# One cross-attention and mixture-of-experts layer on one core: inverse square roots on GpSimd, six hidden chunks of the first batch ahead of the router

## Chip, core and metric

The kernel runs on one core of one Trainium2 chip. The metric is the device time of one execution in microseconds (us), the median of three runs.

## The reference

Two batches of 256 tokens with 128 features attend to 512 context rows each, then go through a top-2 mixture of eight experts. Cut to what matters:

```python
x = x + softmax(layernorm(x) @ ctx.T * scale) @ ctx     # scale: rows of layernorm(x), every 64th token
n = layer_norm(x, g1, be1)
x = x + n + (n @ mix_w + mix_b)
n = layer_norm(x, g2, be2)
probs = softmax(n @ router_w)                            # 8 experts, the two largest kept
h = silu(n @ w1[e] + b1[e])                              # 128 -> 512
y = h @ w2[e] + b2[e]                                    # 512 -> 128
out = x + sum over e of combine[e] * y[e]
```

All is float32. The weights of the experts are 4 MB.

## The kernel before

The 512 tokens are four rows of tiles (T = 4) of 128 tokens, two per batch. Every engine has its own list of instructions, written out by hand, and waits on semaphores for the others.

The head. SyncE issues all loads in one queue (lines 216 to 232): the rows for the scale, x, the context of both batches (line 220), the constants, the expert weights. TensorE first runs products of zeros that keep its clock up (`keep_warm`, line 830). VectorE makes the statistics of the layer norms. An inverse square root is a chain of seven dependent small instructions on VectorE (`seed`, `squares`, `ratios`, `quadratics`, `second_factor`, `finish`, lines 450 to 482), which are listed between other work where there is any (lines 515 to 535 and 677 to 732). There are six places: one for the scale rows, one for the first norm of x, and then for each batch one of two values per token (norm after attention and the norm with be1) and one of the second norm. Attention goes row by row: scores, row maximum (`row_max`), exponential on ScalarE (`softmax`), turned probabilities (`turn_probs`, `half_pT`), product with the context (`attend`) and x1 (`attended`). Then x1 is turned (`turn_x1`) and multiplied with the prepared mixing weights (`mix`), giving x2 (`make_zb`, `make_x2`), whose normalised rows are u2 (`make_u2`). u2 is turned (`turn_u2`) into n2T, of which n2h is the high part in a short format and n2l the rest (`n2_low`, line 652).

The experts. A product in full precision is three passes of TensorE (`three_passes`, lines 968 to 972): high with high, low with high, high with low. The 32 chunks (eight experts of four, 128 hidden features each) are numbered n. `hidden(n)` makes a chunk for all 512 tokens, ScalarE applies SiLU (line 413), ScalarE or, for chunks 0 and 1, VectorE (line 767) makes its high half `hidh` (line 420), and VectorE makes the low half `hidl` by a subtraction (line 773). `project(n)` multiplies it with the second weights, six chunks later (LAG = 6). Chunks 0 to 3 are made in halves, batch 0 first (`early_hidden`). The weights too are split in high (casts on ScalarE and VectorE) and low (`first_low` and `second_low` on GpSimd, lines 265 and 269). The last expert runs unsplit (line 1024). There are four buffers of hid, hidh and hidl, so ScalarE's SiLU n waits for low half n-4 and its high half for projection n-4.

The router. `logits` are made on TensorE per batch, the largest by `route_top`, exponentials on ScalarE (line 405), then ScalarE loads another table for SiLU. VectorE picks the two largest (`route_largest`, `route_pick`, `route_weights`, lines 739 to 757), the weights are turned on TensorE, written to memory and read back spread over all partitions (lines 234 to 238), and `weigh` applies them to each expert's result. VectorE's list there:

```python
            route_largest()
            route_pick()
            route_weights()
            route_turned()
            for n in range(LAST):
                low_part(n)
                if n % FC == 3 and n // FC + ACT_HIGH < E:
                    first_high(n // FC + ACT_HIGH)
```

and GpSimd's, from the second pair of u2 on: first_low(2), second_low(1), first_low(3), four sums for the residual (line 274), second_low(2), second_low(3), then the weights of experts 4 to 7 and the accumulation (line 303).

## Time and profile before

| | us |
|---|---|
| median of three runs | 81.07 (80.95 to 81.21) |
| profiled execution | 80.94 |
| its span, first to last instruction | 79.2 |
| TensorE busy | 71.5 |
| VectorE busy | 68.0 |
| ScalarE busy | 52.8 |
| GpSimd busy | 35.3 |

The profile is one execution. Times count from the start of its span. PE is TensorE's matmul, PEld its weight load, DVE is VectorE, ACT ScalarE, POOL GpSimd, SP SyncE. Matmuls overlap, so their durations are longer than the distance between two. In windows PEclk is the clock granted to TensorE as a share of full speed. "released by" in square brackets is what ended the engine's idle time before an instruction. Several instructions of one line stand in one row with their count, and the duration is then that of the whole stretch. Some tiles share a name in the rows: hid is called probs, u2 is called qn.

### The profile page before, as it was taken

The numbers are of one execution on the slowest core, as the hardware profiler recorded it, in microseconds if no ns is written. First come the engines' busy times: TensorE is split into PE (matmuls) and PEld (weight loads), VectorE is DVE, ScalarE is ACT, GpSimd is POOL, SyncE is SP. The second block draws the span as 40 slices with busy tenths as digits, with TensorE's granted clock in tenths as the row PEclk, the third lists the DMA queues.
The fourth block names the chain that finished last, engine by engine and source line by source line (L and its number), as shares of the span: only waits on it lengthen the run. The fifth ranks groups of instructions, "written<-read, shape, count | busy, mean of one in ns | idle before, by whom it ended". The sixth has DMA issues, their size and how long they took to land.

```text
span 79.2 us, 1262 instructions
## 1 busy us (share of the span) xinstructions
PE 71.5 (90%) x349; PEld 54.2 (68%) x350; DVE 68.0 (86%) x203; ACT 52.8 (67%) x114; POOL 35.3 (45%) x35
## 2 busy tenths in 40 slices
PE   4999999998924999968999999999999999999960
PEld 1333647996602799717888888888888888889950
DVE  2899889589999967699999999999999999973570
ACT  6107879656304999938997969989669979980000
POOL 5007256620000499980590870029935918077000
PEclk9999999999999858999999999999999999999999
DMA  0686879999900000005984000000000000000004
GB/s 2 161 248 171 186 216 343 351 330 333 282 24 0 0 4 0 0 8 143 326 297 162 0 4 8 0 0 0 0 0 0 0 0 0 0 0 8 0 6 126
DMA packets 9234, 7.40 MB, mean 93 GB/s; under 512 B 696, under 2 KB 7308, under 8 KB 9228
## 3 DMA queue, kind: packets, MB, share of 16 engines
q1 hardware_dynamic: 9228, 7.32, 30.6%
q8 instruction: 3, 0.05, 0.3%
q14 instruction: 3, 0.02, 0.1%
HBM read 7.04 MB, written 0.28 MB: 93 GB/s over the span
## 4 chain that ended last, share of the span: by engine, by line
PE 82%; DVE 13%; issue 1%; DVEq 0%
PE bank L968 18%; PE bank L972 18%; PE bank L969 17%; PE bank L833 8%; PE bank L837 7%; PE bank L1024 5%; PE bank L875 4%; PE bank L898 3%; DVE hidl L773 2%; PE bank L961 2%; DVE hidh L767 1%; DVE stats L632 1%; DVE x L569 1%; DVE x L627 1%; DVE zb L618 1%
## 5 line engine op out<-in xcount | busy, mean ns | idle before, releaser
L773 DVE TENSOR_TENSOR hidl<-probs,hidh 128x512 fp32r<-128x512 f32 x28 | 27.7, 1031 | 0.1
L413 ACT ACTIVATE probs<-bank,const_cols 128x512 f32<-128x512 f32 x32 | 21.7, 690 | 5.3 <-DVE hidl L773 5.1
L265 POOL TENSOR_TENSOR w1l<-w1s,w1h 128x512 fp32r<-128x512 f32 x8 | 11.3, 1416 | 18.1 <-DVE qn L636 9.9
L420 ACT CAST hidh<-probs 128x512 fp32r<-128x512 f32 x26 | 16.1, 617 | 0.7 <-PE bank L972 0.7
L968 PE MATMUL bank<-n2h,w1h 128*128 128x512 f32 (+1 forms) x36 | 14.2, 394 | 0.0
L303 POOL TENSOR_TENSOR pT<-pT 128x512 f32<-128x512 f32 x5 | 8.6, 1718 | 12.5 <-DVE pT L784 12.4
L969 PE MATMUL bank<-n2h,w1l 128*128 128x512 f32 (+1 forms) x36 | 13.8, 384 | 0.0
L972 PE MATMUL bank<-n2l,w1h 128*128 128x512 f32 (+1 forms) x36 | 13.8, 382 | 0.0
L972 PE MATMUL bank<-hidl,w2h 128*128 128x512 f32 x28 | 11.0, 393 | 0.9 <-DVE hidl L773 0.9
L968 PE MATMUL bank<-hidh,w2h 128*128 128x512 f32 x28 | 11.1, 397 | 0.1
L969 PE MATMUL bank<-hidh,w2l 128*128 128x512 f32 x28 | 11.0, 393 | 0.0
L269 POOL TENSOR_TENSOR w2l<-w2s,w2h 128x512 fp32r<-128x512 f32 x7 | 10.6, 1514 | 0.9 <-DVE w2h L490 0.9
L833 PE MATMUL bank<-zeros 128*128 128x512 bf16 x22 | 7.9, 513 | 1.2 <-DVE zeros L492 1.2
L972 PEld LDWEIGHTS bank<-n2l,w1h 128*128 128x128 f32 x36 | 7.4, 204 | 1.3
L968 PEld LDWEIGHTS bank<-n2h,w1h 128*128 128x128 f32 x36 | 7.3, 204 | 1.2
L969 PEld LDWEIGHTS bank<-n2h,w1l 128*128 128x128 f32 x36 | 7.3, 204 | 1.0
L972 PEld LDWEIGHTS bank<-hidl,w2h 128*128 128x128 f32 x28 | 5.3, 188 | 2.5 <-DVE hidl L773 1.3
L784 DVE SCALAR_TENSOR_TENSOR pT<-bank,const_cols,weight_all 128x512 f32<-128x512 f32 x7 | 5.2, 741 | 1.6 <-PE bank L972 1.6
L968 PEld LDWEIGHTS bank<-hidh,w2h 128*128 128x128 f32 x28 | 5.2, 187 | 1.7 <-POOL w2l L269 0.6
L969 PEld LDWEIGHTS bank<-hidh,w2l 128*128 128x128 f32 x28 | 5.3, 188 | 1.1
L833 PEld LDWEIGHTS bank<-zeros 128*128 128x128 bf16 x23 | 2.6, 121 | 4.2 <-issue 2.2
L837 PE MATMUL bank<-ident,qn 128*128 128x128 f32 x8 | 2.1, 301 | 2.4 <-DVE qn L636 2.4
(121 smaller groups left out, 111.7 us busy)
## 6 DMA issues: line engine op xcount, KB each, us to landing
w1s<-in_L_ffn_w_dram SPq DMA_DIRECT2D x8, 256.0 KB, 6.1
w2s<-in_L_ffn_w_dram SPq DMA_DIRECT2D x8, 256.0 KB, 6.1
weight_all<-weight_rows SPq DMA_DIRECT2D x7, 256.0 KB, 4.9
kv<-in_ctx_dram SPq DMA_DIRECT2D x2, 256.0 KB, 3.4
xs<-in_x_dram SPq DMA_DIRECT2D x2, 128.0 KB, 2.2
out_dram<-result SPq DMA_DIRECT2D x2, 128.0 KB, 1.8
mixw<-in_L_ffn_mix_w_dram SPq DMA_DIRECT2D x1, 64.0 KB, 1.8
mixb<-in_L_ffn_mix_b_dram SPq DMA_DIRECT2D x1, 64.0 KB, 3.4
```

Of the source, the lines that this page charges most:

```text
L265: nc.gpsimd.tensor_tensor(w1l[:, e], w1s[:, e], w1h[:, e].bitcast(F32), ALU.subtract).then_inc(w1l_ready, 1)
L269: nc.gpsimd.tensor_tensor(w2l[:, e], w2s[:, e], w2h[:, e].bitcast(F32), ALU.subtract).then_inc(w2l_ready, 1)
L303: nc.gpsimd.tensor_tensor(acc, acc if e > 1 else y_part[:, 0], y_part[:, e % 2], ALU.add).then_inc(acc_ready, 1)
L413: nc.scalar.activation(hid[:, n % H_BUFS], chunk_ps(n)[:], ACT.Silu, bias=const_cols[:, n:n + 1]).then_inc(hid_ready, 1)
L420: nc.scalar.copy(hidh[:, n % H_BUFS], hid[:, n % H_BUFS]).then_inc(hidh_ready, 1)
L773: nc.vector.tensor_tensor(hidl[:, n % H_BUFS], hid[:, n % H_BUFS], hidh[:, n % H_BUFS].bitcast(F32), ALU.subtract).then_inc(hidl_ready, 1)
L784: nc.vector.scalar_tensor_tensor(out=y_part[:, e % 2], in0=y_ps[e % Y_BANKS][:], scalar=const_cols[:, bias:bias + 1], in1=weight_all[:, e] ...
L833: nc.tensor.matmul(warm_ps[:], zeros[:, 0:P], zeros[:], start=True, stop=True)
L837: return nc.tensor.transpose(dst[:, n * P:(n + 1) * P], src, ident[:])
L968: nc.tensor.matmul(ps, high, moving_high, start=start, stop=False)
L969: nc.tensor.matmul(ps, low, moving_high, start=False, stop=False)
L972: return nc.tensor.matmul(ps, high, moving_low, start=False, stop=stop)
```

## The change

1. Each inverse square root becomes a variance on VectorE and one power of -0.5 on GpSimd. The second norm has statistics of its own, so that its list can be written apart.
2. The first context load is issued by ScalarE.
3. The turn of x1 of batch 0 and its mix products are listed before the last attention product. The first pair is taken through its second norm before the fourth row's attention is added to x.
4. The high part of n2 comes from a second turn in PSUM (VectorE), no longer from n2T.
5. Six chunks of batch 0 are made early instead of four, then batch 1 of the same; the logits of all tokens come after that. Banks are dealt out anew.
6. The routing follows low half 3 on VectorE, its turn low half 5; GpSimd waits for four low halves before its third first_low. The number of warm products changes.

The diff, cut:

```diff
-    LAST_B2_AT = 13
-    WEIGH_LAG = 10
-    WARM_START = 10
-    WARM_KEYS = 2
-    WARM_NORMS = 8
+    LAST_B2_AT = 15
+    WEIGH_LAG = 11
+    FIRST_ALONE = 4
+    ROUTE_AT = 3
+    ROUTE_TURNED_AT = 5
+    EARLY = 6
+    WARM_START = 7
+    WARM_KEYS = 3
+    WARM_NORMS = 4
     WARM_INPUTS = 3
+    WARM_SECOND = 8
...
+            pool.wait_ge(minus_half_set, 1)
+            pool.wait_ge(var_rows_ready, 1)
+            nc.gpsimd.tensor_tensor(rstd0[:, rows], var_eps[:, rows], minus_half[:, 0:1], ALU.pow).then_inc(rstd_rows_ready, 1)
+            for b in range(B):
+                pool.wait_ge(var0_ready, b + 1)
+                nc.gpsimd.tensor_tensor(rstd0[:, pair(b)], var_eps[:, pair(b)], minus_half[:, 0:TB], ALU.pow).then_inc(rstd0_ready, 1)
...
+            rstd1_of(0)
+            rstd2_of(0)
+            rstd1_of(1)
+            rstd2_of(1)
             pool.wait_ge(u2_dve, T - 1)
             first_low(2)
             second_low(1)
+            pool.wait_ge(hidl_ready, FIRST_ALONE)
             first_low(3)
+            second_low(2)
             for i in range(T):
                 residual(i)
-            second_low(2)
             second_low(3)
...
+            act.dma_start(kv[:, 0], kv_tok[0]).then_inc(kv_in[0], 16)
...
+            turned_n2(0)
             first_high(3)
             second_high(2)
+            shifted(0)
+            shifted(1)
             second_high(3)
+            turned_n2(1)
+            shifted(2)
+            shifted(3)
...
+            def n2_high(b):
+                dve.wait_ge(u2_tp, b + 1)
+                nc.vector.tensor_scalar(n2h[:, tok(b)], n2h_ps[b][:, 0:S], const_cols[:, G2], const_cols[:, BE2], ALU.mult,
+                                        ALU.add).then_inc(n2h_ready, 1)
...
             attended(1)
             x1_stats(1)
+            aggregate(0)
+            variances1(0)
             recip_sum(3)
             attended(2)
             x1_stats(2)
+            make_zb(0)
+            make_zb(1)
+            shift1_of(0)
+            make_x2(0)
+            make_x2(1)
+            x2_stats(0)
+            x2_stats(1)
+            aggregate(0, second)
+            variances2(0)
             attended(3)
             x1_stats(3)
+            aggregate(1)
+            variances1(1)
+            dve.wait_ge(rstd2_ready, 1)
+            shift(shift2, rstd2[:, pair(0)], 0, shift2_ready, second)
+            make_u2(0)
+            make_zb(2)
+            make_zb(3)
+            n2_high(0)
+            make_x2(2)
+            make_x2(3)
+            n2_low(0)
+            x2_stats(2)
+            x2_stats(3)
             shift1_of(1)
+            aggregate(1, second)
+            variances2(1)
             make_u2(2)
             make_u2(3)
+            n2_high(1)
             n2_low(1)
+            route_top()
...
-            route_largest()
-            route_pick()
-            route_weights()
-            route_turned()
             for n in range(LAST):
                 low_part(n)
+                if n == ROUTE_AT:
+                    route_largest()
+                    route_pick()
+                    route_weights()
+                if n == ROUTE_TURNED_AT:
+                    route_turned()
...
             attend(1)
+            turn_x1(0)
             prepare_mix()
             turn_probs(3)
+            turn_x1(1)
             attend(2)
+            mix(0)
+            mix(1)
             attend(3)
-            turn_x1(0)
-            turn_x1(1)
-            mix(0)
             turn_x1(2)
-            mix(1)
             turn_x1(3)
             mix(2)
             mix(3)
...
             turn_u2(0)
             keep_warm(WARM_INPUTS)
-            logits(0)
+            for n in range(EARLY):
+                early_hidden(n, 0)
+            keep_warm(WARM_SECOND, warm_second_ps)
             turn_u2(1)
-            for n in range(2):
-                early_hidden(n, 0)
-            logits(1)
-            for n in range(2, H_BANKS):
-                early_hidden(n, 0)
-            for n in range(H_BANKS):
+            keep_warm(2 * WARM_INPUTS, warm_second_ps)
+            for n in range(EARLY):
                 early_hidden(n, 1)
-            for n in range(H_BANKS, NCH):
+            logits()
+            for n in range(EARLY, NCH):
                 hidden(n)
-                if n == H_BANKS:
-                    turn_weights()
                 if n >= LAG:
                     project(n - LAG)
+                if n == EARLY + 3:
+                    turn_weights()
```

## Rows read from the trace of the kernel before

**Rows 1.** The page: busy time by engine, and the last chain's share by engine.
```profile
PE 71.5 (90%) x349; PEld 54.2 (68%) x350; DVE 68.0 (86%) x203; ACT 52.8 (67%) x114; POOL 35.3 (45%) x35
...
PE 82%; DVE 13%; issue 1%; DVEq 0%
```

**Rows 2.** Chain of waits in order of time: start us, us, what.
```profile
35.90 0.50 PE bank L972
...
50.03 0.23 PE bank L972
```

**Rows 3.** Busy time of each engine in two us of the expert phase.
```profile
56.00:58.00 2.00, 2.00 (x11) 1.61 (x10) 2.00 (x2) 1.47 (x3) 2.00 (x2) 1.00 0.00 0
```

**Rows 4.** VectorE's low halves, line 773: duration ns min/median/max.
```profile
L773 DVE TENSOR_TENSOR hidl<-probs,hidh x28: 674/684/1797, 34.2 to 69.5; 128x512 fp32r<-128x512 f32 x28
```

**Rows 5.** Timeline of VectorE from the first high half: start us, us, what.
```profile
33.01 1.16 DVE L767 CAST hidh<-probs 128x512 fp32r<-128x512 f32 x1
34.20 1.65 DVE L773 TENSOR_TENSOR hidl<-probs,hidh 128x512 fp32r<-128x512 f32 x1
35.77 0.41 DVE L767 CAST hidh<-probs 128x512 fp32r<-128x512 f32 x1
36.22 1.90 DVE L773 TENSOR_TENSOR hidl<-probs,hidh 128x512 fp32r<-128x512 f32 x3
...
38.70 4.71 DVE L773 TENSOR_TENSOR hidl<-probs,hidh 128x512 fp32r<-128x512 f32 x4
...
44.00 4.09 DVE L773 TENSOR_TENSOR hidl<-probs,hidh 128x512 fp32r<-128x512 f32 x3
```

**Rows 6.** Timeline of GpSimd in the expert phase.
```profile
30.89 1.74 POOL L274 TENSOR_TENSOR resid<-x1s,x 128x128 f32<-128x128 f32 x4
32.59 2.71 POOL L269 TENSOR_TENSOR w2l<-w2s,w2h 128x512 fp32r<-128x512 f32 x2
38.53 1.42 POOL L265 TENSOR_TENSOR w1l<-w1s,w1h 128x512 fp32r<-128x512 f32 x1 [3.23 <-DVE w1h L486]
```

**Rows 7.** Timeline of SyncE's issues: the two context loads.
```profile
2.15 1.02 SPq L220 DMA_DIRECT2D kv<-in_ctx_dram  x2
```

**Rows 8.** Timeline of GpSimd in the head.
```profile
0.27 0.10 POOL L1075 MEMSET const-float32-1.0<- 128x1 f32 x1
...
6.39 1.35 POOL L257 TENSOR_SCALAR kvs<-kv,scale_cols 128x128 f32<-128x128 f32 x2 [4.30 <-DMA kv<-in_ctx_dram]
...
9.74 1.27 POOL L265 TENSOR_TENSOR w1l<-w1s,w1h 128x512 fp32r<-128x512 f32 x1 [1.58 <-DVE w1h L486]
```

**Rows 9.** Timeline of VectorE: last norm, from its variance to both rows scaled.
```profile
24.61 0.16 DVE L600 TENSOR_SCALAR var_eps<-meanvar 128x2 f32<-128x2 f32 x1
...
26.14 0.60 DVE L636 TENSOR_SCALAR qn<-x,meanvar,rstd 128x128 f32<-128x128 f32 x2
```

**Rows 10.** Timeline of ScalarE: second normed half's route to the first SiLU.
```profile
29.02 0.26 ACT L405 ACTIVATE gate<-bank,negtop 128x8 f32<-128x8 f32 x1
...
30.13 1.28 ACT L413 ACT_TABLE_LOAD   x1
```

**Rows 11.** Timeline of ScalarE: the first four SiLUs and the first high half.
```profile
31.43 2.42 ACT L413 ACTIVATE probs<-bank,const_cols 128x512 f32<-128x512 f32 x4
33.73 0.63 ACT L420 CAST hidh<-probs 128x512 fp32r<-128x512 f32 x1
```

**Rows 12.** Timeline of VectorE: the routing.
```profile
30.14 0.38 DVE L742 MAX8 top<-gate 128x8 f32<-128x8 f32 x4 [0.36 <-ACT gate L405]
...
30.65 0.31 DVE L745 COPY wanted<-top 128x8 f32<-128x8 f32 x1
...
31.92 0.34 DVE L756 TENSOR_TENSOR weight<-picked,gate_rec 128x32 f32<-128x32 f32 x1
```

**Rows 13.** Windows: TensorE idle, then its clock (third number from the end).
```profile
22.50:24.50 2.00, 0.00 (x0) 0.00 (x0) 2.00 (x17) 0.03 (x1) 0.00 (x0) 1.00 0.03 7
...
27.00:30.00 3.00, 3.00 (x16) 3.00 (x16) 2.01 (x6) 3.00 (x14) 3.00 (x3) 0.50 0.01 3
```

More of the change, by code:

```diff
@@ L208, in chunk_ps @@
             return more_hid_ps.get(n, hid_ps[n % H_BANKS])
+        rows = slice(T, T + 1)
+        norm1 = [slice(b * 2 * TB, (b + 1) * 2 * TB) for b in range(B)]
+        norm2 = [slice(2 * T + b * TB, 2 * T + (b + 1) * TB) for b in range(B)]
+        second = T + 1
         def pair(b):
@@ L496, in _ @@
             step(nc.vector.memset(meanvar[:], 1.0))
-            rows, norm0 = slice(T, T + 1), slice(0, T)
+            nc.vector.memset(minus_half[:], -0.5).then_inc(minus_half_set, 1)
             def x_stats(i):
@@ L574, in x1_stats, with aggregate @@
                 step(nc.vector.bn_stats(stats[:, i], x1[:, i]))
-            norm1 = [slice(b * 2 * TB, (b + 1) * 2 * TB) for b in range(B)]
-            norm2 = [slice(2 * T + b * TB, 2 * T + (b + 1) * TB) for b in range(B)]
-            def aggregate(c, b):
+            def aggregate(b, first=0):
                 settle()
-                for i in range(b * TB, (b + 1) * TB):
+                for i in range(first + b * TB, first + (b + 1) * TB):
                     step(nc.vector.bn_aggr(meanvar[:, i], stats[:, i]))
-                last_step[c.start] = steps[0]
@@ L602, in shift @@
-            def shift(dst, rstd, b, done):
-                nc.vector.scalar_tensor_tensor(out=dst[:, pair(b)], in0=meanvar[:, pair(b), 0], scalar=-1.0, in1=rstd,
+                settle()
+                nc.vector.tensor_scalar(var_eps[:, c.start:c.start + TB], meanvar[:, pair(b), 1], 1.0 + EPS, EPS * EPS,
+                                        ALU.mult, ALU.add).then_inc(var1_ready, 1)
+                nc.vector.tensor_scalar(var_eps[:, c.start + TB:c.stop], meanvar[:, pair(b), 1], EPS, None,
+                                        ALU.add).then_inc(var1_ready, 1)
@@ new lines, in variances2, with shift @@
+            def variances2(b):
+                settle()
+                nc.vector.tensor_scalar(var_eps[:, norm2[b]], meanvar[:, second + b * TB:second + (b + 1) * TB, 1], EPS, None,
+                                        ALU.add).then_inc(var2_ready, 1)
+            def shift(dst, rstd, b, done, first=0):
+                nc.vector.scalar_tensor_tensor(out=dst[:, pair(b)], in0=meanvar[:, first + b * TB:first + (b + 1) * TB, 0],
+                                               scalar=-1.0, in1=rstd,
@@ L671, in _ @@
             attended(0)
+            x1_stats(0)
             half_pT(2)
@@ L950, in turn_u2, with logits @@
                     last = turn(n2T_ps[b], k, u2[:, i])
+                    if b == 0:
+                        last = turn(n2h_ps[b], k, u2[:, i])
                 last.then_inc(u2_tp, 1)
[L953 to L962 removed]
+            def logits():
+                pe.wait_ge(routw_in, 16)
+                pe.wait_ge(n2T_ready, B)
+                for i in range(T):
+                    last = nc.tensor.matmul(logit_ps[:, i * E:(i + 1) * E], n2T[:, i * P:(i + 1) * P], routw[:], start=True,
+                                            stop=True)
                 last.then_inc(logit_ready, 1)
```

259 lines of the change are left out of this document (70 added, 189 removed).

## Prediction, before the result was known

> **What bounds the kernel now.** I read the page first, then the chain of waits in order of time, then the timelines of VectorE and GpSimd over the expert phase, and last the head. TensorE is busy 90% of the span and holds 82% of the last chain, VectorE is busy 86% [rows 1]. The chain shows where it turns [rows 2]: the first projection's last pass (against the low half of chunk 0) runs at 35.90 and ends at 36.40, and from there each 128x512 pass follows the last after 0.23 us without a gap. A chunk is six passes, three hidden and three projecting, so 1.38 us. What remains after 36.40 is fixed work, and the end is 36.40 plus that, as long as nobody starves TensorE.
>
> The reader should see that VectorE is nearly a second bound. Between 36 and 70 us it is never idle; in one stretch as in the others it is busy 2.00 of 2.00 us, with GpSimd busy too [rows 3]. It makes the low half of each chunk, which takes 0.68 us at best and 1.80 at worst [rows 4]. The worst ones are explained by GpSimd. GpSimd's two subtractions of 32.59 to 35.30 [rows 6] meet VectorE's first cast, 1.16 us where the next one takes 0.41, and its first low half, 1.65 us and done at 35.85 [rows 5]. A GpSimd tensor operation takes 1.27 us alone [rows 8]; cast and low half end about 0.2 and 0.55 us after a GpSimd operation does. So I read the two as taking turns: a 128x512 subtraction on GpSimd holds VectorE up by some 1.2 us if VectorE runs an operation with SBUF operands of this kind.
> The Trainium skill states it in GPSIMD Engine Reference, section 8 (key points): the two share SBUF interfaces, and instructions of VectorE contend that have two SBUF inputs or run in a two-port mode. The trace agrees, 0.68 against 1.80. If the rule did not hold for what is moved, only VectorE's own added work would count, and the sum below would end near 81.1 (the second rival) in place of 84.6.
>
> VectorE's lead: low half k is needed when the third pass of projection k starts, at 36.17 + 1.384k, from which k=10 gives 50.0, where the chain indeed has such a pass [rows 2]. Low halves 1 to 3 end at 38.12, 4 to 7 at 43.41, 8 to 10 at 48.09 [rows 5]. The lead is about 2 us at k=3 (40.3 less 38.1) and 1.9 at k=10.
>
> **The change, part by part.**
> (a) *Loads and start.* SyncE issues the two context loads from 2.15, 0.51 us each [rows 7]; the first now goes out on ScalarE's queue, so the second is issued 0.51 earlier. It landed at 6.39 and GpSimd's two scalings of it (1.35 us) gate the second batch's keys [rows 8]. With the first load out of the way it may land earlier still. Bounds: 0.5 (issue only) and 1.3 (until the queries bind). I take 0.85, as the two loads followed each other before and the second moved its data behind the first. Seven warm products at the start in place of ten free TensorE earlier for the scale's turn; the second batch's keys stay the later of the two gates, so that adds nothing. If they did not, the bound of 1.3 covers it. Everything behind moves by the 0.85, as the weights of the first experts are issued 0.51 earlier too.
> (b) *The power.* No row shows one. The nearest small GpSimd instruction is a 128x1 memset of 0.10, a 128x512 subtraction takes 1.27 [rows 8]. I take 0.35, nearer the low end, since it has 1 to 4 elements per partition; with hand-overs about 0.5. VectorE's seven-step chains go, some 0.15 a step. Six are used. Those of the first two norms and of the second norm's first pair are covered by batch norm statistics and attention rows on VectorE; two are bare (first and second norm of the second pair), so 1.3 in place of 0.35 costs 1.9, and 0.10 gives back 0.5. In the last norm, from the variance at 24.61 to the first scaled row at 26.14 took 1.53 [rows 9]; now 0.16+0.5+0.05, so 0.8 less. The other small steps (28 instructions in four chains) mostly filled gaps.
> (c) *Head on VectorE and ScalarE.* Listing the new order with the same durations, still without (a): the first pair is scaled near 21.8 instead of 24.7, the second near 26.0 instead of 26.74 [rows 9]. The tail of that list in my estimate: VectorE's high half waits for both turned rows of the first pair until 22.7 and takes 0.5, two x2 rows 0.5, the low half 0.35, two statistics and a shift 0.5, aggregates and variance 0.5, hand-over and power 0.45, and the two scaled rows 0.6 [rows 9], which end at 26.0. The second gains less because its mix products wait for the fourth attention row, listed after the first pair's second norm, and because two normed halves are made ahead of its statistics.
> (d) *TensorE up to the router.* Six half chunks of batch 0 (18 passes of 256 columns, 0.115 each at the pace of [rows 2]) end near 26.0, eight warm products of 256 columns near 26.8, then the turn, the high half by VectorE until 27.7, the full half by ScalarE until 28.3, the low half (held by GpSimd's two subtractions, which begin when the second pair is scaled) until 28.9, and 16 passes of batch 1 until 30.75. Only then come the logits (0.6) and the largest logit (0.2). The first gate started at 29.02 and the table load at 30.13, so gates take 1.1, and the load 1.28 [rows 10]. The first SiLU: 30.75+0.6+0.2+1.1+1.3 = 34.0, less (a) 33.15. It was at 31.43 [rows 11]; putting the logits behind six chunks costs it 1.7 us.
> (e) *First low half.* The routing (30.14 to 32.26 [rows 12]) no longer stands ahead of it and GpSimd is kept quiet: 33.15 + 0.69 (SiLU) + 0.41 + 0.68 = 34.98 with hand-overs, against 35.85. Hidden chunks 0 to 6 are done by then in both kernels, so the first projection ends near 35.3 instead of 36.4: gain 1.1.
> (f) *Where the routing and GpSimd's work go.* Low halves 1 to 3 now follow ScalarE's high halves, which come after four SiLUs (2.42 us, then 0.63 [rows 11]), and take 2.9 us instead of 2.27: 0.65 later. After low half 3 VectorE has the routing, two casts and low halves 4 to 7; GpSimd, let go at the same moment, has five 128x512 subtractions (first low 3, second low 2 and 3, and then the two of expert 4, which alone were there before [rows 6]) and four residual sums (1.74 [rows 6]). Copy and products of the routing read SBUF and wait for GpSimd as the rest: the copy took 0.31 and the last product 0.34 [rows 12]. In turns: 5 x 1.27 + 1.74 + four low halves at 0.58 + two casts at 0.34 + 0.4 for the routing's own such operations = 11.5, less 0.4 for overlap; it was 5.3 (38.12 to 43.41 [rows 5]). So 5.8 more. Nothing there hides it: VectorE has no idle time after 36 us, and before the change this work stood ahead of low half 0, where TensorE had six chunks of its own to make. Who waits: the projections for low halves 4 to 10, ScalarE's SiLU n for low half n-4, TensorE for the turned weights (0.2), and GpSimd's queue as a whole, in which the accumulations stand last.
>
> **Sum.** Low half 10 ends at 48.09 - 0.87 + 0.65 + 5.8 = 53.7. TensorE needed it at 50.0, so projection 10 comes 3.7 later than before, and the 17 that follow have their old pace. TensorE's own view: 1.1 earlier at the start, 0.2 for the weights' turn, about 4.6 of stalls at projections 4 to 10. The later move of the weighing and of the last bias sums shifts VectorE's work past that, at no cost; the weights' broadcast starts some 10 us later and lands before the first weighing, as that waits for low half 11. The profiled execution took 80.94 (span 79.2), 0.13 under the median of 81.07: 80.94 + 3.7 = 84.6, and I say 84.6.
>
> **Rivals.**
> *The head's gain stays (80.2, chance 0.19).* The moved work would fit VectorE's lead and the gaps in which it waits for the high halves. Then only (e) and the turn of the weights count: 81.07 - 1.1 + 0.2 = 80.2. For it: VectorE leads by 2 us at k=3, the later low halves run at 0.6 wherever GpSimd is quiet, and the head may gain more than I list. Against it: 6.5 us of added work (0.65 and 5.8) against 2 us of lead. It decides from the point where the added work is under 2.7 us (0.87 gained plus 1.9 of lead) and falls below.
> *They cancel (81.1, chance 0.08).* GpSimd's operations would cost VectorE nothing and only its own added work counts, routing 2.1 and 0.65: low half 10 ends at 48.09 - 0.87 + 2.75 = 50.0, which is when it was needed before.
> *The clock falls again (86.2, chance 0.12).* TensorE stood idle from 22.50 to 24.50 and ran at half clock, 1.2 GHz, from 27 to 30 [rows 13]. If the wait for the fourth row (some 1.5 us of idleness near 19) does the same, half chunks take 0.21 and the first SiLU comes 1.5 us later: 84.6+1.6. The shorter idle time speaks against it.
> *The power is slow, at 1.3 us or more (86.5, chance 0.07).*
> That the powers would not run on GpSimd as one instruction each belongs here too: more of them would stand in the same two bare places.
> The forecast itself has 0.54.
>
> **The numbers.** Likeliest 84.6, its own range 83 to 86 from (a) and (b). Faster 0.19, same 0.08, slower 0.73 (0.54 + 0.12 + 0.07); 0.3% is about what a measurement of this kernel can tell. The range reaches down into the cases with small added work, to 80.1, and up to 86.9 for clock and power.
>
> **What would show it.** Right: a first SiLU later than 31.43 while low half 0 ends before 35.85; low halves 4 to 7 spread over some 11 us beside GpSimd; TensorE waiting for line 773's successor at projections 4 to 10. Wrong: a gapless chain of passes from the first projection on, with VectorE's low halves unhindered; or a first SiLU before 31 us, which would mean that I have the head too long.

## The result, and the profile after

The changed kernel takes 88.67 us (median of 4 runs, 88.48 to 89.78) against 81.06 (80.95 to 81.21) for the kernel before in the same comparison. The ratio is 1.0966, 95% interval 1.0873 to 1.1058. The forecast was 84.6 with a range to 86.9. The sign was right, but the change costs 7.6 us and not 3.5, so the forecast has less than half of the loss. The profiled run of the changed kernel took 88.48, with a span of 86.4 beside 79.2 before. The ratios leave out runs more than 1.5% above the fastest of the same kernel; the medians count every run.

The page of the changed kernel, busy time and then the last chain's shares:

```profile
PE 73.5 (85%) x366; PEld 54.1 (63%) x366; DVE 65.2 (75%) x156; ACT 52.8 (61%) x114; POOL 40.6 (47%) x42
...
PE 42%; DVE 26%; POOL 10%; ACT 7%; issue 7%; DMA 3%; SPq 0%; DVEq 0%; ACTq 0%; POOLq 0%
```

Against [rows 1], VectorE has less to do (68.0 to 65.2), and yet it holds twice the share of the chain. GpSimd, which held none, holds 10%. No engine became the bound: several now wait for one another in turn.

VectorE's timeline of the changed kernel, the head and the stretch that answers to [rows 5, 9, 12]:

```profile
22.65 0.61 DVE L588 SCALAR_TENSOR_TENSOR zb<-x,rstd,mix_const 128x128 f32<-128x128 f32 x2 [0.90 <-POOL rstd L295]
...
26.26 0.60 DVE L606 TENSOR_SCALAR qn<-x,meanvar,rstd 128x128 f32<-128x128 f32 x2 [0.81 <-POOL rstd L299]
27.87 0.54 DVE L612 TENSOR_SCALAR n2h<-bank,const_cols 128x256 fp32r<-128x256 f32 x1 [1.01 <-PE bank L781]
29.18 0.54 DVE L618 TENSOR_TENSOR n2l<-n2T,n2h 128x256 fp32r<-128x256 f32 x1 [0.76 <-ACT n2T L418]
32.71 0.19 DVE L624 TENSOR_REDUCE negtop<-bank 128x4 f32<-128x32 f32 x1 [2.99 <-PE bank L903]
36.14 0.43 DVE L709 CAST hidh<-probs 128x512 fp32r<-128x512 f32 x1 [3.23 <-ACT probs L446]
36.60 0.69 DVE L715 TENSOR_TENSOR hidl<-probs,hidh 128x512 fp32r<-128x512 f32 x1
...
37.66 1.41 DVE L715 TENSOR_TENSOR hidl<-probs,hidh 128x512 fp32r<-128x512 f32 x2
39.48 0.69 DVE L715 TENSOR_TENSOR hidl<-probs,hidh 128x512 fp32r<-128x512 f32 x1 [0.41 <-ACT hidh L453]
...
40.59 0.98 DVE L687 COPY wanted<-top 128x8 f32<-128x8 f32 x1
...
44.44 2.64 DVE L715 TENSOR_TENSOR hidl<-probs,hidh 128x512 fp32r<-128x512 f32 x2
...
47.20 3.28 DVE L715 TENSOR_TENSOR hidl<-probs,hidh 128x512 fp32r<-128x512 f32 x2
```

There are two things to see. First, VectorE stands idle for 2.99 and 3.23 us ahead of the first cast, where it used to do the routing. Second, from low half 3 (done at 40.17) to low half 7 (50.48) it needs 10.3 us where it needed 5.3.

GpSimd's timeline of the changed kernel:

```profile
2.96 0.58 POOL L258 TENSOR_TENSOR rstd<-var_eps,minus_half 128x1 f32<-128x1 f32 x1 [0.86 <-DVE var_eps L497]
5.08 0.71 POOL L261 TENSOR_TENSOR rstd<-var_eps,minus_half 128x2 f32<-128x2 f32 x1 [1.54 <-DVE var_eps L508]
5.96 0.91 POOL L261 TENSOR_TENSOR rstd<-var_eps,minus_half 128x2 f32<-128x2 f32 x1 [0.17 <-DVE var_eps L508]
6.71 1.26 POOL L266 TENSOR_SCALAR kvs<-kv,scale_cols 128x128 f32<-128x128 f32 x2
...
21.51 1.11 POOL L295 TENSOR_TENSOR rstd<-var_eps,minus_half 128x4 f32<-128x4 f32 x1 [0.43 <-DVE var_eps L563]
...
40.25 1.29 POOL L274 TENSOR_TENSOR w1l<-w1s,w1h 128x512 fp32r<-128x512 f32 x1 [10.81 <-DVE hidl L715]
41.51 1.30 POOL L278 TENSOR_TENSOR w2l<-w2s,w2h 128x512 fp32r<-128x512 f32 x1
42.76 2.07 POOL L283 TENSOR_TENSOR resid<-x1s,x 128x128 f32<-128x128 f32 x4
44.80 1.74 POOL L278 TENSOR_TENSOR w2l<-w2s,w2h 128x512 fp32r<-128x512 f32 x1
46.49 1.75 POOL L274 TENSOR_TENSOR w1l<-w1s,w1h 128x512 fp32r<-128x512 f32 x1
48.20 1.73 POOL L278 TENSOR_TENSOR w2l<-w2s,w2h 128x512 fp32r<-128x512 f32 x1
```

A power takes 0.58 for one element per partition, 0.70 to 0.91 for two and 1.04 to 1.11 for four. The third power starts at 5.96, because its x rows come late (the two loads of x took 2.8 and 3.2 us to land, before 2.2 and 2.3), and the second context's scaling waits behind it until 6.71, where it used to start at 6.39 [rows 8]. Then GpSimd waits 10.81 us and lets everything go at once.

TensorE's timeline of the changed kernel, and behind it ScalarE's, which answers to [rows 10, 11]:

```profile
26.57 1.05 PE L777 MATMUL bank<-zeros 128*128 128x256 bf16 x8
27.45 0.38 PE L781 MATMUL bank<-ident,qn 128*128 128x128 f32 x2
...
31.72 0.95 PE L903 MATMUL bank<-routw,n2T 128*128 128x8 f32 x8
...
37.70 0.63 PE L914 MATMUL bank<-hidl,w2h 128*128 128x512 f32 x1
...
42.81 0.40 PE L914 MATMUL bank<-hidl,w2h 128*128 128x512 f32 x1
...
56.10 0.40 PE L914 MATMUL bank<-hidl,w2h 128*128 128x512 f32 x1
```

```profile
28.51 0.57 ACT L418 ACTIVATE n2T<-bank,const_cols 128x256 f32<-128x256 f32 x1 [2.70 <-DVE n2h L612]
...
32.99 0.27 ACT L438 ACTIVATE gate<-bank,negtop 128x8 f32<-128x8 f32 x1 [3.34 <-DVE negtop L624]
...
34.12 1.28 ACT L446 ACT_TABLE_LOAD   x1
35.42 2.43 ACT L446 ACTIVATE probs<-bank,const_cols 128x512 f32<-128x512 f32 x4
```

The second pair's rows were ready at 26.86, and their turn runs at 27.45, behind the eight warm products. The normed halves are read from one bank one after the other (VectorE 27.87, ScalarE 28.51). The logits stand behind all the half chunks. The first SiLU comes at 35.42, 4.0 later than in [rows 11].

Windows of the changed kernel (the last three columns are the granted clock, DMA share and GB/s):

```profile
34.00:36.40 2.40, 0.00 (x0) 0.00 (x0) 0.26 (x1) 2.37 (x5) 0.00 (x0) 0.98 0.01 3
36.40:38.00 1.60, 1.29 (x3) 0.89 (x4) 1.53 (x4) 1.60 (x4) 0.00 (x0) 0.50 0.00 0
```

TensorE stands idle while it waits for the first SiLU and its cast, and then it is granted half of its clock, 1.2 GHz, so the first passes follow one another after 0.43 us instead of 0.23.

TensorE's waits from 36 us on (what it waited for, total us, times, longest), also of the changed kernel:

```profile
PE bank L910 <- DVE hidh L709: 3.2, 1, 3.2
PE bank L914 <- DVE hidl L715: 1.4, 2, 0.7
PE bank L910 <- POOL w1l L274: 0.5, 1, 0.5
```

The third pass of projection k, read from TensorE's timeline of both kernels, tells how the delay builds up. Projection 0 runs at 37.70, 1.8 later than before (35.90 [rows 2]). Projection 3 (42.81) is 2.6 later after the half clock, projection 8 (52.90) 5.8, and projection 10 (56.10) 6.2, as it stands here in the kernel before:

```profile
49.87 0.39 PE L972 MATMUL bank<-hidl,w2h 128*128 128x512 f32 x1
```

Until projection 21 the delay grows by only 0.2 more. At projection 22 it grows by 0.7, of which 0.5 is the wait for GpSimd's low weights. The span ends 7.2 later.

### The profile page after: what moved, and what is told of

Its sections match the earlier page's. It is cut to its first block, busy times and chain, and to the rows that moved or that the text cites. A ratio compares the mean times of both kernels' runs of the same rounds, so it can differ in the third digit from the quotient of the medians.

```text
span 86.4 us, 1262 instructions
## 1 busy us (share of the span) xinstructions
PE 73.5 (85%) x366; PEld 54.1 (63%) x366; DVE 65.2 (75%) x156; ACT 52.8 (61%) x114; POOL 40.6 (47%) x42
## 4 chain that ended last, share of the span: by engine, by line
PE 42%; DVE 26%; POOL 10%; ACT 7%; issue 7%; DMA 3%; SPq 0%; DVEq 0%; ACTq 0%; POOLq 0%
PE bank L914 10%; DVE hidl L715 9%; PE bank L910 9%; PE bank L911 8%; PE bank L972 4%; PE bank L819 4%; DMA xs<-in_x_dram 3%; PE bank L781 3%; POOL pT L328 3%; POOL rstd L295 3%; ACT probs L446 2%; PE bank L842 2%; POOL w1l L274 2%; POOL rstd L261 2%; ACT hidh L453 1%
## 5 line engine op out<-in xcount | busy, mean ns | idle before, releaser
L715 DVE TENSOR_TENSOR hidl<-probs,hidh 128x512 fp32r<-128x512 f32 x28 | 29.1, 1077 | 0.8 <-ACT hidh L453 0.7
L328 POOL TENSOR_TENSOR pT<-pT 128x512 f32<-128x512 f32 x5 | 7.9, 1573 | 13.9 <-DVE pT L726 13.7
L914 PE MATMUL bank<-hidl,w2h 128*128 128x512 f32 x28 | 12.1, 431 | 1.5 <-DVE hidl L715 1.4
L777 PE MATMUL bank<-zeros 128*128 128x512 bf16 (+1 forms) x31 | 8.2, 408 | 1.2 <-DVE zeros L481 1.2
L777 PEld LDWEIGHTS bank<-zeros 128*128 128x128 bf16 x31 | 3.1, 110 | 3.4 <-issue 1.7
L842 PE MATMUL bank<-kv,pT 128*128 128x128 f32 x32 | 4.2, 275 | 0.0
```

The lines of the kernel that those rows point to most:

```text
L328: nc.gpsimd.tensor_tensor(acc, acc if e > 1 else y_part[:, 0], y_part[:, e % 2], ALU.add).then_inc(acc_ready, 1)
L715: nc.vector.tensor_tensor(hidl[:, n % H_BUFS], hid[:, n % H_BUFS], hidh[:, n % H_BUFS].bitcast(F32), ALU.subtract).then_inc(hidl_ready, 1)
L777: nc.tensor.matmul(spare, zeros[:, 0:P], zeros[:, 0:spare.shape[1]], start=True, stop=True)
L842: last = nc.tensor.matmul(attn_ps[i][:, 0:D], pT[:, i, j * P:(j + 1) * P], kv[:, i // TB, j], start=(j == 0), stop=(j == KC - 1))
L914: return nc.tensor.matmul(ps, high, moving_low, start=False, stop=stop)
```

## The experiments

All ratios are to the kernel before, timed on the same chip.

**The powers in the changed kernel.** All four lines of power subtract instead, so the norms scale by other values.

```diff
-nc.gpsimd.tensor_tensor(rstd1[:, norm1[b]], ..., ALU.pow)
+nc.gpsimd.tensor_tensor(rstd1[:, norm1[b]], ..., ALU.subtract)
```

> The six powers are replaced by a subtraction of the same shape, so that the norms (and all behind them) have other values; nothing else changes. Theory A (the head's slow powers are a part, the rest is VectorE's and GpSimd's work moved behind low half 3): the two bare powers of 1.11 and 0.70 us fall to about 0.2 each, and GpSimd's scaling of the context comes some 0.5 to 1 earlier, so about 2 us less than 88.67: 86.5. Theory B (the power alone is the loss): near 81.

It took 88.21 (1.083 [1.0748, 1.0913]). GpSimd's small operations fell to 0.19 to 0.30 and the second pair's rows came 0.66 earlier (their scaling started at 25.60), but their turn came at 27.28 instead of 27.45, behind the half chunks and warm products, and the first SiLU at 35.18. The medians differ by 0.46, and the intervals of the two ratios overlap. Both theories missed: the power hardly counts while TensorE's own list stands ahead of the turn.

**GpSimd not held back.**

```diff
-            pool.wait_ge(hidl_ready, FIRST_ALONE)
```

> GpSimd no longer waits for four low halves; all else as in the changed kernel. Theory A: its three subtractions and four residual sums run between 29.4 and about 35.7, before the first high half at 36.1, and leave VectorE's stretch from low half 3 to 7 (10.3 us): 3 us less, 85.5. Theory C (the wait shelters the first low halves, and the load costs the same wherever it runs): no gain, or slower by up to 1 us, 88.5 to 89.7.

It took 86.84 (1.0659 [1.0596, 1.0723]). The stretch from low half 3 to 7 took 7.2 instead of 10.3, although TensorE fell to half clock from 22 to 25.5 in that run and the first SiLU came at 36.14. The hold is worth 1.8 in the medians and 3.1 points of the ratio. TensorE lost 3.6 us between projections 3 and 10 of the changed kernel, and here 0.2, but as it was also at half clock until 42 us, it asked for the low halves later.

**Routing back ahead of the first low half.**

```diff
-                if n == ROUTE_AT:
-                    route_largest(); route_pick(); route_weights()
...
+            route_largest(); route_pick(); route_weights()
             weighing = {e * FC + WEIGH_LAG: e for e in range(E - 1)}
```

> Largest, pick and weights are listed ahead of low half 0; the turn of the weights stays behind low half 5. Theory A: the gates are ready at 34.1, and the 2.1 us of routing run beside the table load and the first SiLU, ending about when the first high half starts (36.1), so it costs at most 0.2 there and takes 2 to 3 us off the stretch behind low half 3: 86. Theory B: no change, 88.7. Against both: if GpSimd's turns fill the same time anyway, under 1 us.

It took 88.16 (1.0842 [1.0766, 1.0917]), less gain than expected. In the profiled run (88.63) TensorE was at half clock from 22 to 25.5, and the first SiLU came 1.15 later, at 36.57. Low halves 4 to 7 did come closer (41.32 to 47.39, 6.1), but GpSimd's queued passes only moved on to the next four, which took 8.9 where the changed kernel has 5.3, and low half 11 ended at 56.24 instead of 55.76. Taking one of the two parts out of the stretch moves the collision instead of ending it.

**Logits ahead of the second batch's half chunks.**

```diff
+            logits()
             for n in range(EARLY):
                 early_hidden(n, 1)
-            logits()
```

> The logits are listed ahead of the six half chunks of batch 1 instead of behind them. Theory A: they run at about 29.1 in place of 31.7, the first SiLU comes about 2.2 earlier, and the end with it, less what TensorE loses: 86.7. Theory D (the first SiLU is not what sets the end, the load behind it is): under 0.5 us, 88.3 or more.

It took 86.79 (1.0692 [1.0629, 1.0756]), as theory A had it. The first SiLU came at 33.95, although TensorE was at half clock from 22 to 25.5 ahead of it. This run also parts the late start from the work behind it. Low half 0 ends at 35.82 and projection 0 runs at 35.87, both as in the kernel before, and yet projection 10 comes 4.7 later than there and the span ends 5.7 later.

**The power alone in the kernel before.** VectorE's seven-step chains go and GpSimd takes the powers; no order is changed. The cut shows one of the six.

```diff
-            seed(norm1[0]); squares(...); ratios(...); quadratics(...); second_factor(...); finish(...)
+            nc.gpsimd.tensor_tensor(rstd1[:, norm1[b]], var_eps[:, norm1[b]], minus_half[:], ALU.pow)
```

> The kernel before, with the six inverse square roots as one GpSimd power each and no other move (order, banks, router and GpSimd's weights as before). A power takes 0.58 to 1.11 us by the trace of the changed kernel; the chain of VectorE it replaces took 1.53 with variance and hand-over in the last norm, so that 0.5 us is won there, and 28 small instructions go elsewhere. Theory A (the loss is in the order, not in the powers): 80.2 to 81.2. Theory B (the powers are the loss): 84 or more.

It took 80.11 (0.9831 [0.9762, 0.99]): faster than the kernel before, and the lowest ratio here. VectorE's timeline of that kernel:

```profile
24.58 0.60 DVE L643 TENSOR_SCALAR qn<-x,meanvar,rstd 128x128 f32<-128x128 f32 x2 [0.81 <-POOL rstd L302]
...
31.26 1.15 DVE L739 TENSOR_TENSOR weight<-picked,gate_rec 128x32 f32<-128x32 f32 x1
...
33.00 0.90 DVE L750 CAST hidh<-probs 128x512 fp32r<-128x512 f32 x1
33.94 0.69 DVE L756 TENSOR_TENSOR hidl<-probs,hidh 128x512 fp32r<-128x512 f32 x1
...
37.48 4.69 DVE L756 TENSOR_TENSOR hidl<-probs,hidh 128x512 fp32r<-128x512 f32 x4
```

Even with the bare wait of 0.81, both rows are scaled at 25.18 instead of 26.74 [rows 9], and low halves 4 to 7 end at 42.17, 1.2 earlier. TensorE had its full clock throughout this run and half clock from 27 to 30 in the kernel before [rows 13], but that is not the gain: the rows are 1.56 ahead before that, and the runs of the kernel before whose mean granted clock was 0.996 or more took 80.95 to 81.59 in the same comparison.

**GpSimd held back alone, in the kernel before.**

```diff
             second_low(1)
+            pool.wait_ge(hidl_ready, 4)
             first_low(3)
+            second_low(2)
             for i in range(T):
                 residual(i)
-            second_low(2)
             second_low(3)
```

> The kernel before, with GpSimd made to wait for four low halves before its third first_low, and its list from there in the order of the changed kernel; nothing else. Theory A: the first high and low half run free of GpSimd (1.7 us earlier), then 5.7 us of GpSimd's turns come on top of VectorE's saturated stretch, which has 1.4 to 2 us of lead: about 2 us slower, 83. Theory C (sheltering the first low halves wins): 79.5.

It took 83.3 (1.0222 [1.0142, 1.0301]). The first low half ends at 33.91 instead of 35.85, as hoped for, and low half 10 at 49.63 instead of 48.09. Projection 0 comes 1.7 earlier, projection 12 is 0.2 later and the end 1.4 later. Holding GpSimd back speeds the first operations up and pays with the next ones.

**The first context load on ScalarE's queue alone, in the kernel before.**

```diff
-            for b in range(B):
-                sp.dma_start(kv[:, b], kv_tok[b]).then_inc(kv_in[b], 16)
+            sp.dma_start(kv[:, 1], kv_tok[1]).then_inc(kv_in[1], 16)
...
+            act.dma_start(kv[:, 0], kv_tok[0]).then_inc(kv_in[0], 16)
```

> The kernel before, with the first context load issued by ScalarE as in the changed kernel. Theory A (the second load's issue comes 0.51 earlier and gates the second batch's keys): 0.4 to 0.9 us faster, 80.2 to 80.7. Rival (the memory traffic delays x by as much): no change, 81.1.

The median was 83.91 (81.72 to 85.63). There is no ratio, as only the fastest run is within the 1.5%, but that one too is above all seven of the kernel before (80.95 to 81.59). VectorE's timeline, from a run of 83.83, shows one cause:

```profile
5.33 0.29 DVE L504 BATCH_NORM_STATS2 stats<-xs 128x6 f32<-128x128 f32 x1 [0.60 <-DMA xs<-in_x_dram]
5.54 0.14 DVE L481 SCALAR_TENSOR_TENSOR rstd<-quad_a,quad_b 128x1 f32<-128x1 f32 x1
...
5.80 0.32 DVE L523 TENSOR_SCALAR qrows<-xrows,meanvar,rstd 8x128 f32<-8x128 f32 x1
```

In the kernel before, the third row of statistics starts at 4.03. Here it waits for its x rows until 5.33, and the last step of the scale's own chain is listed behind it. The loads of x and of the context now run at the same time, the two loads of x taking 2.8 and 3.7 us to land instead of 2.2 and 2.3. The Trainium skill says so in Trainium Kernel Development and Optimization, Key Constraints: transfers issued from different engines' queues run on the same 16 DMA engines and interleave, so a second queue saves issue time only. The trace agrees.

The first attention row of that run came 2.9 late (17.26 and not 14.37). The first scaled row of x came 1.6 late, and the way from there took 1.3 more, in which TensorE was at half clock from 9.5 to 12.9 us. How much of the 83.91 is the queue's and how much the clock's is not shown.

**The three orders undone together, in the changed kernel** (e2, e3 and e4 at once).

> The changed kernel with three of its moves undone together: GpSimd does not wait for low halves, largest, pick and weights ahead of low half 0, logits ahead of batch 1's six half chunks. Theory A: 2.0 to 2.4 from the logits, 3.1 from GpSimd (as the stretch from low half 3 to 7 gave in the single run), and now 1.5 from the routing, since GpSimd no longer fills that time: 82. If the three overlap (one bound behind all): 84.5.

It took 83.28 (1.0166 [1.009, 1.0243]). By the ratios the three take 8.0 points away together, where e2, e3 and e4 took 3.1, 1.2 and 2.7 one by one, 7.0 in sum. The parts may hold each other up a little, but with intervals of 0.6 to 0.9 points to each side that is not shown.

**On top of that: the queue put back** (the edit of e7 reversed, e9), **a shorter list ahead of the second turn** (e10), **and both** (e11).

```diff
-    EARLY = 6
+    EARLY = 4
-    WARM_SECOND = 8
+    WARM_SECOND = 0
```

> This is the version with the three undone parts (logits ahead of batch 1's half chunks, GpSimd not held back, the routing's vector work ahead of the first low half; 83.28 measured) in which the first context load is issued by SyncE again. Theory A: the other queue only moves the wait. It brings the context 0.85 earlier, but the x rows that share the DMA engines with it land up to 0.9 later (second pair's statistics at 4.91 where the kernel before has its third row at 4.03), so the second pair's power runs at 5.96 and holds GpSimd's context scaling until 6.71. Undoing it then leaves the time within 0.5: 82.8 to 83.8. Rival B, step (a) of the prediction: the move is worth 0.85 on the head of the chain, so undoing it costs it: 84.1. Rival C: it costs as it did in the kernel before (83.91 to 81.17), so undoing it gains 1.5 or more: under 82.

> The version with the three undone parts, with four chunks' halves instead of six listed ahead of the second turn, and without the eight warm products behind them. Theory A: the second batch's turn stood behind TensorE's own list: at 29.04 in the version with three undone, 27.45 in the changed kernel, though the last u2 row was there 0.6 earlier. Two half chunks are 6 x 0.115 = 0.69 and eight warm products 0.88, so the turn comes as soon as u2(3) is there, at most 1.5 earlier, and the first SiLU with it; with the lists behind unchanged the time is 83.3 - 1.2 = 82.1 (81.5 to 82.6). Rival B: the idle TensorE ahead of the turn lets the clock fall, and the chain is where it was: 83 or more, with half clock between 27 and 31. Rival C: the six chunks themselves were worth something later (two chunks fewer done ahead): 83.5 to 84.

> Both edits at once (first context load on SyncE again; four half chunks and no warm products ahead of the second turn). Theory A adds them: 81.6 to 82.4. Were the rest of the change free (the power is a gain of 1.0 by itself), this would reach 80.2; theory A says that it does not, as the order of the second norm (pair by pair, with n2's high half made twice) stays. Rival B (clock) 83 or more.

They took 83.07 (1.0245 [1.0175, 1.0314]; fastest run 81.75), 82.22 (1.0082 [1.0041, 1.0123]) and 81.81 (1.0012 [0.9964, 1.0061]). With the load back on SyncE the first attention row comes at 13.72, with it on ScalarE's queue at 14.00 in the changed kernel and 14.17 in e10; the kernel before had 14.37. So the head's gain is not the queue's, which takes 0.3 to 0.5 of it away. As e9's time stands beside e8's within the spread of both, that is shown by the stage and not by the total. The shorter list brings the first SiLU to 32.59, and with the queue put back to 32.12, from 32.70 in e9. The two together reach the kernel before, not more.

**The routing alone moved, in the kernel before.** The turned weights need a bank of their own for it.

```diff
-        weightT_ps = bank[0]
+        weightT_ps = bank[4]
...
-            route_largest(); route_pick(); route_weights(); route_turned()
...
                 low_part(n)
+                if n == 3:
+                    route_largest(); route_pick(); route_weights()
+                if n == 5:
+                    route_turned()
...
```

> The kernel before with the routing alone moved: largest, pick and weights behind the fourth low half, the weights' turn behind the fourth full chunk after the early ones, their copy behind the sixth low half, the weighing one step later. Theory A: the vector work of the routing (3.1 with its steps) lay in the wait for the first SiLU and now lies in the chain of low halves, and GpSimd's passes stretch it: the first low half ends 0.9 earlier (35.0), the eighth 2 later, and the time is 81.1 + 2 = 83.1 (82.3 to 84). Rival B: the low halves have slack behind them, as TensorE works through full chunks meanwhile: 81.1 within 0.4. Rival C: the earlier first low half is worth its 0.9: 80.2.

It took 82.37 (1.0137 [1.0089, 1.0186]), at the low end of theory A. The first low half ends at 34.57 instead of 35.85, but low half 7 at 45.12 instead of 43.41. TensorE was at half clock from 26 to 33 in it, and in the kernel before from 27 to 30. That is not what costs: projections 0 and 3 still come 0.2 and 0.3 earlier than before, and between projections 3 and 6 TensorE, at full clock, loses 1.2.

**Powers made cheap in e11's version, and its two readings swapped.** The first edit is that of e1 again, with the same other norms. The second:

```diff
-                if b > 0:
-                    act.wait_ge(n2h_ready, b + 1)
...
                 dve.wait_ge(u2_tp, b + 1)
+                if b > 0:
+                    dve.wait_ge(n2T_ready, b + 1)
```

> The version of e11 with each power replaced by a subtraction of the same operands, so that the norms scale by other values. Theory A: with the second turn no longer behind TensorE's list, the powers' length counts: a subtraction takes 0.19 to 0.30 where the power takes 0.70 to 1.11, VectorE's waits of 0.90 and 0.81 fall to some 0.2 each, the second pair's u2 comes 1.2 earlier, and the first SiLU with it (32.12 to 30.9). Time 81.5 - 1.1 = 80.4 (80.0 to 80.8). Rival B, from the run of the changed kernel with the same substitution (0.46 gained): something else follows directly behind, 81.0 to 81.4.

> The version of e11 in which the second batch's turned u2 is read for the logits first (ScalarE, n2T) and for the high half second (VectorE, n2h), the other way round than in the change. Theory A: n2T came at 27.64 instead of 27.0, so the logits start at 27.7 instead of 28.35, the first SiLU at 31.5, and the time falls by 0.6: 80.9 (80.5 to 81.2). Rival B: the first SiLU comes earlier, but the first low half does not, as VectorE's routing (30.84 to 33.1 in e11) sets it and GpSimd slows it: 81.5 within 0.3.

The cheap powers gave a median of 83.05 without a ratio; the fastest run took 81.23, beside 81.15 for the fastest of e11. The swap gave 81.93 (1.0046 [1.0002, 1.0091]; fastest 81.18). So neither gained anything, as rival B had it both times, and the timelines show how. VectorE in e11, then in e13:

```profile
32.81 0.33 DVE L697 TENSOR_TENSOR weight<-picked,gate_rec 128x32 f32<-128x32 f32 x1
33.07 0.41 DVE L708 CAST hidh<-probs 128x512 fp32r<-128x512 f32 x1
33.52 0.82 DVE L714 TENSOR_TENSOR hidl<-probs,hidh 128x512 fp32r<-128x512 f32 x1
34.26 1.51 DVE L708 CAST hidh<-probs 128x512 fp32r<-128x512 f32 x1
```

```profile
32.59 0.38 DVE L697 TENSOR_TENSOR weight<-picked,gate_rec 128x32 f32<-128x32 f32 x1
32.89 1.53 DVE L708 CAST hidh<-probs 128x512 fp32r<-128x512 f32 x1
34.46 0.69 DVE L714 TENSOR_TENSOR hidl<-probs,hidh 128x512 fp32r<-128x512 f32 x1
```

GpSimd in e11, then in e13:

```profile
31.78 2.02 POOL L284 TENSOR_TENSOR resid<-x1s,x 128x128 f32<-128x128 f32 x4
33.76 1.74 POOL L279 TENSOR_TENSOR w2l<-w2s,w2h 128x512 fp32r<-128x512 f32 x1
```

```profile
31.21 1.71 POOL L284 TENSOR_TENSOR resid<-x1s,x 128x128 f32<-128x128 f32 x4
32.87 1.27 POOL L279 TENSOR_TENSOR w2l<-w2s,w2h 128x512 fp32r<-128x512 f32 x1
```

In e13 everything comes 0.58 earlier (first SiLU 31.54), and then the cast meets the GpSimd subtraction that begins at 32.87. It takes 1.53 instead of 0.41, so the first low half ends at 35.15 and not at 34.34. In e14 the first SiLU did not even come earlier (32.09). The logits started 0.6 earlier (27.75), but their largest came at 29.40 as in e11, because the second n2 low half, listed ahead of it, took 1.19 beside GpSimd; the first cast then took 1.55. In e11 the collision fell on the second cast instead, and after it both kernels are almost level (low half 7 at 43.17 and 42.89).

**Bettering the power alone.** e15 takes the first cast ahead of the turned weights' copy; e16 does that, lists the second logits ahead of all half chunks and makes the second n2T ahead of the first n2 low half.

```diff
+                    if n == 0:
+                        route_turned()
                     dve.wait_ge(first_hidh_ready, n + 1)
...
+            logits(1)
-            for n in range(2):
+            for n in range(H_BANKS):
                 early_hidden(n, 0)
-            logits(1)
```

> The kernel before with the power alone (e5, 80.11), and with the cast of the first hidden chunk ahead of the copy of the turned weights instead of behind it. Theory A: VectorE waited 0.38 for the weights' turn at 32.4 and copied for 0.28; the cast fits into the wait, so the first low half ends 0.4 earlier and the time is 79.7 (79.4 to 80.0). Rival B: the first product of the projection waits for the copied weights, which come 0.4 later now, and nothing is gained: 80.1 within 0.2.

> As e15, and with the second batch's logits ahead of all half chunks: VectorE reads n2T of the second pair as soon as it is turned (26.0), ahead of the first batch's low half, and TensorE takes the second logits next (26.7 instead of 27.45). Theory A: the gates end 0.7 earlier, the first SiLU starts as soon as chunk 0 is there (29.9 instead of 30.43), and VectorE begins the routing when it is through with the second n2l (29.6 as before), so only what ScalarE had held back moves: 79.5 (79.1 to 79.9). Rival B: the first batch's low half comes 0.6 later, TensorE stands bare at 26 to 27.4 and the clock falls, or n2l of the second batch ends later: 80.3 to 81.

They took 80.65 (0.9892 [0.9819, 0.9965]) and 80.56 (0.9909 [0.9864, 0.9953]): both faster than the kernel before, by 1%, and neither shown faster than the power alone at 0.9831. Both theories of a gain on top missed. In e16 the first SiLU came at 29.90 instead of 30.43, and the routing's last two operations took 1.35 and 1.19 beside GpSimd, so the first low half ended at 34.38 beside 34.63.

## Why the prediction missed

First the stages of the profiled runs. The time follows the end of low half 11 by 31.6 to 32.9 us in these, wherever that end was moved to:

| kernel | first SiLU | low half 0 ends | 3 ends | 7 ends | 11 ends | profiled run |
|---|---|---|---|---|---|---|
| before | 31.43 | 35.85 | 38.12 | 43.41 | 49.36 | 80.94 |
| changed | 35.42 | 37.29 | 40.17 | 50.48 | 55.76 | 88.48 |
| forecast for it | 33.15 | 34.98 | | | | 84.6 |
| e2, GpSimd let go | 36.14 | 38.01 | 40.90 | 48.08 | 53.38 | 86.31 |
| e4, logits ahead | 33.95 | 35.82 | 38.70 | 48.99 | 54.26 | 86.79 |
| e9, four parts undone | 32.70 | 35.81 | 38.08 | 43.55 | 48.83 | 81.75 |
| e5, power alone | 30.43 | 34.63 | 36.89 | 42.17 | 48.10 | 80.08 |

And the third pass of projection k on TensorE, in us later than in the kernel before:

| kernel | k = 0 | 3 | 10 | 22 |
|---|---|---|---|---|
| changed | 1.8 | 2.6 | 6.2 | 7.2 |
| e2, GpSimd let go | 2.5 | 4.4 | 4.6 | 5.0 |
| e4, logits ahead | 0.0 | 0.3 | 4.7 | 5.7 |
| e9, four parts undone | 0.0 | 0.0 | 0.2 | 0.5 |
| e11, five parts undone | -1.5 | -0.7 | -0.5 | -0.2 |
| e5, power alone | -1.2 | -1.2 | -1.2 | -1.1 |

*What bounds the kernel.* It held. TensorE's passes and VectorE's low halves are nearly level, and a GpSimd operation delays VectorE's. The moved work is delayed in the same way: casts take 0.41 alone and 1.5 beside GpSimd, the routing's copy 0.14 in e2 and 0.98 in the changed kernel. The page of the Trainium skill that the prediction cites (GPSIMD Engine Reference, section 8) has the two share their SBUF interfaces, and the trace agrees. A second page of the Trainium skill, SBUF — State Buffer ("SBUF: two separate sides"), puts it as an exclusive lock for a whole instruction, which goes with a cast that waits out the subtraction that began at 32.87.

*(a), the load's queue, missed in sign.* It was taken as a gain of 0.85. With the context load on the other queue the loads of x take 2.8 to 3.7 us to land instead of 2.2 to 2.3 (changed kernel, e7 and e10). With the third power ahead of GpSimd's scaling, the head gained 0.37 (first attention row at 14.00, not 14.37), and with the load left alone it would have gained 0.65 (13.72 in e9).

*(b), the power, was under-sized.* It takes 0.58 to 1.11 and not 0.35; the bounds of 0.10 and 1.3 held it. The two waits listed as bare are so, 0.90 and 0.81, and it also queues ahead of other GpSimd work, which I had not counted. In the changed kernel cheap powers give back only 0.46 in the medians (e1), as TensorE's own list is what comes late next.

*(c), VectorE's list, was too short.* Less (a), the second pair was to be scaled at 25.15, and was at 26.86. Of these 1.7 us, 0.5 is (a) and 0.66 the length of the powers (26.20 in e1). The other 0.55 is my own list, which also had the first batch's n2 low half ready 1.4 too early (24.56 measured).

*(d), the way to the first SiLU, is the step that failed most*: 35.42 and not 33.15, though the mechanism that it named (logits behind the half chunks) was right, and undoing it in e4 gave 1.9 in the medians. It follows from (a) to (c). The six half chunks cannot end before the first batch's low half has come, so they end at 26.57 and not at 25.15, and the warm products and the turn stand behind them: 27.45 where 25.95 was listed, 0.6 of it with the rows already waiting. From there my terms held until the logits (4.3 from turn to logits, 4.0 listed). Logits and the largest logit took 1.27 instead of 0.8; gates and table load took the 2.4 listed.

*(e) missed for that reason.* The first low half ended 1.4 later than before, not 0.9 earlier. From SiLU to its end it took 1.87, where 1.83 was listed. And TensorE, idle for it for 3.2 us, started at half clock, which costs 0.8 by projection 1. The clock was among my rivals, but near 19 us. There TensorE waited 1.9 us in the changed kernel and kept its clock; after the same wait it was at half clock from 22 to 25.5 in e2, e3 and e4. In the changed kernel it fell where the change had made a new wait.

*(f) held.* From low half 3 to 7 I had 11.1 against 5.3, and it took 10.3; low half 10 ended at 55.15 and not at 53.7, as all of it began 2.3 later. The delay at projection 10 was put at 3.7 and was 6.2: a start 1.8 later in place of 1.1 earlier, and 4.4 of stalls and half clock where 4.8 were listed. The size of these stalls does not rest on the late start, as e4 has 4.7 at projection 10 from a start on time. The 3.7 left out what comes after projection 10: 1.0 in the span, 0.7 of it at projection 22, where TensorE waits for low weights from GpSimd. Together that is 2.5 and 1.0 of the 4.1 us between forecast and median; 0.3 lies outside the span, and 0.2 is the median's distance from the profiled run.

*What stays open.* With five parts undone the kernel is at 81.2 (profiled run) to 81.8 (median), the power alone at 80.1. Both powers and the shared bank were tried as the cause of the last microsecond (e13, e14), and neither is it by itself. TensorE's third passes show where it is lost: e11 is ahead of e5 at projection 0 by 0.3, falls 0.7 back at projection 1, when its second cast meets GpSimd's pass, and 0.3 at projection 22, which starts when GpSimd's low weights are ready. GpSimd's list starts later in e11 because it waits for the second pair, which is scaled at 25.97 and not at 24.58, so it ends at 35.50 and not at 33.62. That the pair-by-pair order makes the second pair late is argued and not shown. I didn't undo that order alone, and the order of the mix products, GpSimd's list and the place of the turned weights' copy differ too.

## What to carry to other kernels

Replace a long chain of small operations by one instruction and leave the order alone first: here that alone was worth 1.7%, and the rest of the change around it cost 11%. Before a step is moved out of a wait, ask which engine fills the wait that is left, and which engines pile up where it lands: here the routing and GpSimd's backlog were moved into the same stretch, which took 10.3 us instead of 5.3 and cost TensorE 3.6. Where two engines delay each other, look at how their operations fall together before counting on a small gain ahead of them: in e13 0.58 us were lost again at the first cast.

## What the runs showed of the hardware

A power on GpSimd takes 0.57 to 0.58, 0.69 to 0.91 and 1.02 to 1.11 us for 1, 2 and 4 elements per partition; a subtraction of the same shapes takes 0.19 to 0.30. A load of 128 KB on one queue took 2.8 to 3.7 us to land with a 256 KB load of another queue beside it (changed kernel, e7, e10), and 2.2 to 2.3 in the kernel before. In the changed kernel TensorE had no product for 3.25 us, and its next passes ran at 0.50 of its clock until about 39.7, 0.43 us apart and then 0.23. Beside a 128x512 subtraction of GpSimd, VectorE's 128x512 cast took 1.5 us instead of 0.41, and its 128x8 copy 0.98 instead of 0.14.
